# Two graph layers and attention on one core: who empties PSUM, who normalises, and a new order on every engine

## The diff under test

The self values of the first layer no longer leave PSUM by ScalarE with a later addition of the bias on GpSimd; one VectorE operation does both. The layer norms of x and of the residual sum are applied by ScalarE as Relu(x * rstd - mean * rstd); VectorE computes the 128x1 term -mean * rstd. The lists of all engines and the use of the eight PSUM banks are laid out anew.

```diff
-        u_ps = [banks[0][:, 0:128], banks[5][:, 0:128]]
-        expT_ps = banks[3][:, 0:128]
-        val_ps = [(banks[2], banks[7], banks[5]), (banks[1], banks[2], banks[6])]
-        ctx_ps = [banks[5], banks[1]]
-        q_ps, k_ps, v_ps = banks[7], banks[4], banks[5]
-        s_ps = [banks[7], banks[4], banks[0], banks[3]]
-        pv_ps = banks[6][:, 0:H * (HD + 1)]
-        wo_ps = banks[4][:, 0:D]
+        u_ps = [banks[3][:, 0:128], banks[3][:, 0:128]]
+        expT_ps = banks[0][:, 0:128]
+        val_ps = [(banks[3], banks[6], banks[5]), (banks[1], banks[2], banks[4])]
+        ctx_ps = [banks[0], banks[4]]
+        q_ps, k_ps, v_ps = banks[3], banks[1], banks[5]
+        s_ps = [banks[0], banks[7], banks[5], banks[6]]
+        pv_ps = banks[7][:, 0:H * (HD + 1)]
+        wo_ps = banks[2][:, 0:D]
...
             def rstd_of(s, g, var_made):
 
                 pool.wait_ge(var_made, g.done())
+                if s in (0, 3) and g.back(1).begun():
+                    pool.wait_ge(ln0_step[3] if s == 0 else res_step[4], g.back(1).done())
...
-            def self_bias(l, g):
-
-                pool.wait_ge(self_copied[l], g.done())
-                if g.back(1).begun():
-                    pool.wait_ge(ctx_made[l], g.back(1).done())
-                pool.tensor_tensor(self_val[l][:, :], self_raw[:, :], bias0_b[:, SELF, :], ALU.add).then_inc(self_made, 1)
...
+            def normalise(src, s, h, made, g):
+
+                act.wait_ge(mean_scaled[s // 3], g.done())
+                if g.back(1).begun():
+                    act.wait_ge(hT_lo_made[h], g.back(1).done())
+                act.activation(h_nat[h][:, :], src, ACT.Relu, bias=mean_scaled_neg[:, s // 3:s // 3 + 1],
+                               scale=rstd[s][:, :]).then_inc(made, 1)
...
-            def normalise(src, s, h, made, g):
+            def scaled_mean(s, normalised, g):
 
                 dve.wait_ge(rstd_made[s], g.done())
                 if g.back(1).begun():
-                    dve.wait_ge(hT_lo_made[h], g.back(1).done())
-                dve.tensor_scalar(h_nat[h][:, :], src, mean_var[s][:, 0:1], rstd[s][:, :], ALU.subtract,
-                                  ALU.mult).then_inc(made, 1)
+                    dve.wait_ge(normalised, g.back(1).done())
+                dve.tensor_scalar(mean_scaled_neg[:, s // 3:s // 3 + 1], mean_var[s][:, 0:1], rstd[s][:, :], -1.0, ALU.mult,
+                                  ALU.mult).then_inc(mean_scaled[s // 3], 1)
...
+            def self_copy(l, g):
+                dve.wait_ge(val_done[l][SELF], g.done())
+                dve.scalar_tensor_tensor(self_val[l][:, :], val_ps[l][SELF][:, 0:D], VAL_SCALE, bias0_b[:, SELF, :], ALU.mult,
+                                         ALU.add).then_inc(self_copied[l], 1)
```

More of the change, by code:

```diff
@@ L175, in two_gnn_blocks @@
         squares = [sb(f"squares{l}", [128, 1]) for l in range(L)]
-        square_junk = sb("square_junk", [128, D + 2])
+        square_junk = [sb(f"square_junk{l}", [128, D + 2]) for l in range(L)]
         sides = [sb(f"sides{l}", [128, 2, 128]) for l in range(L)]
         val = [sb(f"val{l}", [128, 2, D + 2]) for l in range(L)]
-        self_raw = sb("self_raw", [128, D])
         self_val = [sb(f"self_val{l}", [128, D]) for l in range(L)]
@@ L422, in step @@
                 if g5.exists():
[L423 to L428, removed]
                     turn_o(g5)
@@ L431, in step @@
                     turn_h(2, v_done, g3)
-                if g1.exists():
-                    turn_h(1, val_done[1][SELF], g1)
-                if g2.exists():
-                    load_x_again(g2)
+                if g4.exists():
+                    turn_probs(3, g4)
+                if t.exists():
+                    if not t.first():
+                        turn_h(0, val_done[0][SELF], t)
+                if g1.exists():
+                    load_x_again(g1)
+                if g4.exists():
+                    turn_probs(1, g4)
+                if g5.exists():
+                    store(g5)
                 if g4.exists():
                     turn_probs(0, g4)
-                if g5.exists():
-                    store(g5)
-            turn_h(0, val_done[0][RIGHT], Graph(0, 0, B - 1))
+                    turn_probs(2, g4)
+                if g1.exists():
+                    turn_h(1, u_done[1], g1)
+            turn_h(0, val_done[0][SELF], Graph(0, 0, B - 1))
             sp.wait_ge(bias_split, 1)
@@ L488, in scale_adj @@
                 if g.back(1).begun():
-                    pool.wait_ge(score_made[2], g.back(1).done())
+                    pool.wait_ge(score_made[0], g.back(1).done())
                 pool.tensor_tensor(adj_s[:, :], adj_late[:, g.parity, :], adj_scale.broadcast_to([128, 128]),
@@ L523, in step @@
                 g1, g2, g3, g4 = t.back(1), t.back(2), t.back(3), t.back(4)
-                if g4.exists():
-                    residual_and_bias(g4)
+                if g3.exists():
+                    rstd_of(3, g3, res_step[3])
                 if t.exists():
@@ L528, in step @@
                         rstd_of(0, t, ln0_step[2])
+                if g4.exists():
+                    probs_lo(3, g4)
                 if g3.exists():
-                    rstd_of(3, g3, res_step[3])
+                    scale_adj(g3)
+                if g4.exists():
+                    probs_lo(1, g4)
                 if g1.exists():
@@ L534, in step @@
                     probs_lo(0, g4)
+                    probs_lo(2, g4)
+                    v_lo_of(g4)
                 if g3.exists():
[L536 to L540, removed]
+                    residual_and_bias(g3)
                 if t.exists():
@@ L637, in self_copy @@
                 if g.back(1).begun():
-                    act.wait_ge(self_made if l == 0 else ctx_made[1], g.back(1).done())
-                act.activation((self_raw if l == 0 else self_val[1])[:, :], val_ps[l][SELF][:, 0:D], ACT.Copy,
+                    act.wait_ge(ctx_made[l], g.back(1).done())
+                act.activation(self_val[l][:, :], val_ps[l][SELF][:, 0:D], ACT.Copy,
                                scale=VAL_SCALE).then_inc(self_copied[l], 1)
+            def normalise(src, s, h, made, g):
[4 more added lines that the diff above has]
+                               scale=rstd[s][:, :]).then_inc(made, 1)
             def side_values(l, side, g):
@@ L679, in step @@
                 g1, g2, g3, g4, g5 = t.back(1), t.back(2), t.back(3), t.back(4), t.back(5)
+                if g4.exists():
+                    head_exps(3, g4)
+                    head_exps(1, g4)
+                if g5.exists():
+                    o_hi_of(g5)
+                if g3.exists():
+                    normalise(x1[:, :], 3, 2, res_step[4], g3)
+                if g2.exists():
+                    side_values(1, 0, g2)
+                if g3.exists():
+                    h_hi_of(2, res_step[4], g3)
+                if g4.exists():
+                    probs_hi(3, g4)
+                    probs_hi(1, g4)
+                    score_sums(2, g4)
+                if g2.exists():
+                    self_copy(1, g2)
+                if t.exists():
+                    if not t.first():
+                        normalise(x_in[:, t.parity, :], 0, 0, ln0_step[3], t)
+                if g2.exists():
+                    side_values(1, 1, g2)
                 if t.exists():
@@ L683, in step @@
                 if g2.exists():
-                    side_values(1, 1, g2)
                     graph_exp(1, g2)
[L686 to L689, removed]
+                if g1.exists():
+                    squares_of(0, g1)
                 if g4.exists():
                     head_exps(0, g4)
-                if g5.exists():
-                    o_hi_of(g5)
+                    v_hi_of(g4)
+                if g3.exists():
+                    qk_hi(0, g3)
                 if g4.exists():
                     probs_hi(0, g4)
-                if g2.exists():
-                    self_copy(1, g2)
+                    score_sums(3, g4)
+                if g3.exists():
+                    qk_hi(1, g3)
+                if g4.exists():
+                    probs_hi(2, g4)
                 if g1.exists():
                     h_hi_of(1, shifted[0], g1)
[L700 to L703, removed]
                 if t.exists():
-                    self_copy(0, t)
                     graph_exp(0, t)
-                if g4.exists():
-                    score_sums(0, g4)
                 if g2.exists():
@@ L711, in step @@
                 if g4.exists():
[L712 to L715, removed]
+                    score_sums(1, g4)
+                    score_sums(0, g4)
                 if g3.exists():
[L717 to L726, removed]
+                    head_exps(2, g3)
             for n in range(3 * L):
                 centre_weight(n)
+            normalise(x_in[:, 0, :], 0, 0, ln0_step[3], Graph(0, 0, B - 1))
             h_hi_of(0, ln0_step[3], Graph(0, 0, B - 1))
```

(208 more changed lines are left out.)

103 lines of the change are left out of this document (10 added, 93 removed).

## What the kernel has to compute

```python
def layer(h, params):                                   # run twice
    u = jnp.einsum('bid,bjd->bij', h, h) / temper
    a = jax.nn.softmax(u, axis=-1)
    delta = a * adjacency_matrix
    attn = delta / (jnp.sum(delta, axis=-1, keepdims=True) + 1e-10)
    hl = h @ wl.T + b_l;  hs = h @ ws.T + b_s;  hr = h @ wr.T + b_r
    ctx = (attn * upper) @ hl + diag(attn)[..., None] * hs + (attn * lower) @ hr
    o = (ctx - mean) / jnp.sqrt(var + LN_EPS) * g + beta
    return relu(o)
...
h = jnp.maximum(_layernorm(x, axis=-1), 0.0)
x = x + layer(layer(h))
h = jnp.maximum(_layernorm(x, axis=-1), 0.0)
x = x + attention(h, adj)      # 12 heads of 32, adj is added to the scores
```

## Baseline

| what | value |
|---|---|
| median time | 2743.86 us |
| profiled execution: time / span | 2747.11 us / 2745.4 us |
| TensorE busy | 2635.4 us (96%) |
| VectorE busy | 2611.7 us (95%) |
| ScalarE busy | 2008.1 us (73%) |
| GpSimd busy | 1310.9 us (48%) |
| TensorE idle until `DVE k_lo L914` | 17.7 us in 65 waits |
| granted clock of TensorE, 1400 to 1600 us | 1.00 |
| start of L1211 x4 in one graph and two graphs later | 1400.77 and 1441.80 us |
| L1211 x4 (weighing values), on the chain | 1.25 to 1.36 us |
| L1191 (value biases), on the chain | 0.18 us |
| nine matmuls of graph scores, timeline | 1404.30 to 1404.80 us |

### One profiled run, no edit

The page is one execution under the profiler, slowest core; times in us unless marked ns, Lnnn a source line. Parts: engine busy times, 40 slices in busy tenths (PEclk is TensorE's granted clock), DMA queues, the critical chain, the costliest instruction groups (busy, mean ns, idle before and its releaser), DMA issues.

```text
span 2745.4 us, 94663 instructions
## 1 busy us (share of the span) xinstructions
PE 2635.4 (96%) x29184; PEld 1815.0 (66%) x29184; DVE 2611.7 (95%) x9926; ACT 2008.1 (73%) x7623; POOL 1310.9 (48%) x1686
## 2 busy tenths in 40 slices
PE   1999999999999999999999999999999999999995
PEld 0566666666666666666666666666666666666663
DVE  6799999999999999999999999999999999999994
ACT  5477777777777777777777777777777777777775
POOL 1255455455455445454454454454454454454543
PEclk9999999999999999999999999999999999999997
DMA  4365555555455555455455455455555455555553
GB/s 132 62 110 118 109 109 118 107 111 117 106 113 117 105 112 119 103 116 115 104 115 116 106 116 113 106 115 113 106 118 111 107 120 109 107 119 110 106 111 73
DMA packets 917516, 301.99 MB, mean 110 GB/s; under 512 B 830563, under 2 KB 917478, under 8 KB 917478
## 3 DMA queue, kind: packets, MB, share of 16 engines
q1 hardware_dynamic: 916758, 301.51, 51.9%
q10 hardware_dynamic: 720, 0.01, 0.0%
HBM read 74.86 MB, written 25.17 MB: 36 GB/s over the span
## 4 chain that ended last, share of the span: by engine, by line
PE 94%; DVE 2%; issue 2%; DMA 1%; SPq 0%; POOL 0%; ACT 0%; DVEq 0%; POOLq 0%; ACTq 0%
PE bank L1174 26%; PE bank L1176 26%; PE bank L1175 26%; PE bank L1211 12%; PE bank L1237 3%; DVE k_lo L914 1%; PE bank L1204 1%; PE bank L1191 1%; DMA wm_raw<-in_w_mha 0%; DMA hT<-h_split 0%; DMA oT<-o_split 0%; POOL prob_hl L512 0%; DMA pT<-prob_hl 0%; DVE bounds L750 0%; SPq L398 0%
## 5 line engine op out<-in xcount | busy, mean ns | idle before, releaser
L1174 PE MATMUL bank<-wd_hi,hT 128*128 128x384 f16 x2304 | 754.7, 328 | 53.8 <-DMA hT<-h_split 53.8
L512 POOL TENSOR_TENSOR prob_hl<-prob,prob_hl 128x384 f16<-128x384 f32 x512 | 540.8, 1056 | 497.7 <-ACT prob_hl L664 497.4
L1175 PE MATMUL bank<-wd_lo,hT 128*128 128x384 f16 x2304 | 753.5, 327 | 0.0
L1176 PE MATMUL bank<-wd_hi,hT 128*128 128x384 f16 x2304 | 753.3, 327 | 0.0
L621 ACT ACTIVATE prob<-score_neg,shifted_top 128x128 f32<-128x128 f32 x1536 | 499.2, 388 | 112.5 <-DVE shifted_top L880 112.5
L933 DVE CUSTOM_DVE_ANT_0 score_neg<-bank,adj_s,scl 128x128 f32<-128x128 f32 x1536 | 454.3, 344 | 2.8 <-issue 2.5
L631 ACT ACTIVATE score_junk<-score_neg 128x128 f32<-128x128 f32 x1536 | 450.3, 297 | 0.0
L1174 PE MATMUL bank<-hT,wm_hi 128*128 128x128 f16 x2304 | 394.9, 220 | 0.0
L1175 PE MATMUL bank<-hT,wm_hi 128*128 128x128 f16 x2304 | 394.8, 220 | 0.0
L1176 PE MATMUL bank<-hT,wm_lo 128*128 128x128 f16 x2304 | 394.7, 220 | 0.0
L476 POOL TENSOR_TENSOR rstd<-var,half_neg 128x1 f32<-128x1 f32 x256 | 158.2, 618 | 492.1 <-DVE var L776 492.1
(11 more groups left out here) (164 smaller groups left out, 7271.7 us busy)
## 6 DMA issues: line engine op xcount, KB each, us to landing
x_in<-in_x SPq DMA_DIRECT2D x128, 192.0 KB, 2.5
x_res<-in_x SPq DMA_DIRECT2D x128, 192.0 KB, 2.7
out<-out_sb SPq DMA_DIRECT2D x128, 192.0 KB, 2.0
adj_in<-in_adj_turned SPq DMA_DIRECT2D x128, 64.5 KB, 2.0
adj_late<-in_adj SPq DMA_DIRECT2D x128, 64.0 KB
pT<-prob_hl SPq DMA_TRANSPOSE x512, 2.9
hT<-h_split SPq DMA_TRANSPOSE x384, 2.7
wd_raw<-in_w_digcn SPq DMA_DIRECT2D x6, 576.0 KB, 8.4
```

The lines of the kernel that those rows point to most:

```text
L512: pool.tensor_tensor(prob_hl[:, r, 1], prob[:, r], prob_hl[:, r, 0], ALU.subtract).then_inc(prob_lo_made[r], 1)
L1174: pe.matmul(out_ap, a_hi, b_hi, start=first, stop=False)
L1175: pe.matmul(out_ap, a_hi, b_lo, start=False, stop=False)
L1176: return pe.matmul(out_ap, a_lo, b_hi, start=False, stop=last)
```

## Expected

The prediction took TensorE to bound the steady state. Winning 17 us at the low part of k and 3 us of issue and small waits gave 2744 - 20 = 2724 us, range 2698 to 2766 us.

## Timing with the edit

New time over old: 1.0429, so slower.

The changed kernel takes 2861.12 us (median of four runs, 2860.59 to 2861.33) against 2743.8 us before: 1.0429 times the time before, 95% interval 1.0415 to 1.0444. The forecast was 2724 us with a range to 2766 us; it missed in direction and in size.

The account below looks back on a forecast made before the run.

Parts of the forecast that it names:

- the change can give back at most about 36 us there: TensorE's chain in the steady state: only 1.4% is not TensorE's, about 36 us over some 2600 us.
- 0.3 us more cover for the low part of k: TensorE between k projection and head scores: 1.3 + 0.50 us of work instead of 1.3 + 0.18 us.
- The 17 us themselves: TensorE before the head scores: 17 us won of the 17.7 us for which the low part of k held it.
- 10 us of doubt: Start and drain: depth of five graphs kept, nothing counted, 10 us of doubt either way.
- VectorE's balance, 0.94 us out and 0.95 us in: VectorE per graph: two normalisations go, two 128x1 operations and one eviction come; nothing gained by count.
- What VectorE gains from a quieter GpSimd: VectorE's operations beside GpSimd, which loses a 1.0 us addition: VectorE may gain some 0.1 to 0.3 us per graph.
- ScalarE gains about half a microsecond per graph and has room.: ScalarE's load: about half a microsecond more work per graph, for which it has room.
- The way to slower that was named: VectorE waiting for ScalarE in the layer-norm chain: 0.8 us per graph, 0.3 over its room, about 2782 us; slower: 0.25.

## Review

### Why the prediction was wrong

The main cause of the measured outcome: in its new order TensorE holds the head scores of every graph until GpSimd has made the low part of v of the graph before, and GpSimd makes it as the last of three operations, 0.95 us after TensorE is ready. With only that wait moved to the semaphore of the operation that really reads the bank last, the kernel took 2736.65 us instead of 2861.12 us: 124 us, more than the whole loss of 117 us.

- **TensorE bounds the steady state, and the change can give back at most about 36 us there.** Right for before (198.85 of 200 us busy). It says only what can be won; nothing in it bounds the loss.
- **"On TensorE, between the k projection and the head scores ... now 1.3 + 0.50 us stand there, 0.3 us more cover for the low part of k ... I take 17 us there."** This is the step that failed. The arithmetic on the low part of k was right: with the mended wait TensorE waits 1.4 us for it in the whole run, against 17.7 us before. But the low part of k was only one of six semaphores before the head scores, and the one that came last in the old order. In the new order v's low part comes last. TensorE's new list names it (`pe.wait_ge(v_lo_made, g4.done())` ahead of `head_scores`, where the old list guarded the bank of v with `v_made`), and GpSimd's new list puts it behind two operations of 0.9 to 1.2 us that themselves wait for ScalarE. Both were to be read before the result.
- **The size of the stall, worked out on one graph.** The path runs from the weighing of values over VectorE's sum, ScalarE's square, exponentials, the high parts of v, of q and of the first probabilities, one group of score sums, the high parts of k and of the second probabilities, and then over GpSimd's low parts of the second probabilities and of v. It starts at 1403.73 us and ends at 1411.14. TensorE has 6.46 us of work beside it, to 1410.19, and moves on at 1411.24. The difference is 1.05 us; the time per graph grew by 0.97 us.
- **The 17 us themselves.** Even with the mended wait a graph takes 20.453 us against 20.467 us before, 1.8 us in the run. The idle time before the head scores went, but TensorE's busy time rose by 11 us (2635.4 to 2646.4). The starts of its matmuls between 1200 and 1530 us show where. In the mended kernel the value biases and the head scores take 0.96 us together in every graph; before the change they took 0.77 us in a graph without a wait. The graph scores just ahead of the head scores take 0.60 us, against 0.50 us. The weighing of values and the transposition became 0.07 us shorter. So the new order of the same matmuls costs TensorE about 0.2 us per graph, and the wait it removes was worth as much in that stretch. The forecast put this at nothing; why these pieces take longer there was not tried. Most of the 10 us by which the mended kernel's span is shorter comes from the start (4.7 us) and the drain (3.4 us), for which the forecast counted nothing with 10 us of doubt.
- **VectorE's balance, 0.94 us out and 0.95 us in.** Right by operation. What VectorE gains from a quieter GpSimd was given as 0.1 to 0.3 us per graph, read from one addition of 1.13 us. VectorE's busy time fell by 238 us, 1.9 us per graph. Only 96 us of this, 0.75 us per graph, came with the two moves in the old order, and there that addition stayed at 1.12 us; the rest came with the new order. Three groups give most of it: the addition of the second layer's shift (1.13 to 0.55 us), the products with the exponentials (0.92 to 0.41 us), and the shifted maxima (0.34 to 0.16 us, four per graph). VectorE was not what TensorE waited for, so this bought nothing.
- **"ScalarE gains about half a microsecond per graph and has room."** Its busy time rose by 117 us, 0.91 us per graph: two normalisations of 0.70 us came and one copy of 0.48 us went. On VectorE a normalisation took 0.47 us. With the norms put back on VectorE the changed kernel took 2862.43 us, so in this order ScalarE's added work cost nothing.
- **The way to slower that was named, VectorE waiting for ScalarE's part of the layer norm, at 2782 us.** It exists, but elsewhere: with only the moves made in the old order the kernel took 2786.32 us, with 137.1 us of such waits. They reached TensorE through VectorE's read of the v projection, which stands right behind them. In the new order VectorE waits 88.7 us there, without loss: it has room, and the mended kernel takes the same time with the norms on either engine (2736.65 and 2736.25 us). So in the new order the move of the norms is harmless, and one wait of that order makes the kernel slow. What the move of the self values does alone was not tried.

### What to carry to other kernels

When an order is laid out anew, list for each operation of the bounding engine all the semaphores it waits for, and find for each where its producer stands in its own engine's new list; the one that came last before is no guide. A wait that guards a buffer should name the operation that reads that buffer last: a later link of the same chain is just as safe, costs nothing while it is early, and here cost 4.5% when it became late. When the profile calls a regular idle time "issue", look in the timeline for what ends just before it on any engine (0.10 us before, in this case).

### What the runs showed of the hardware

VectorE's operations on two SBUF tiles depend on what GpSimd does beside them. The same product of 128x256 took 0.42 us after the change and 1.11 us where GpSimd's low part of v was moved ahead; the same addition of 128x384 went from 0.55 to 0.91 us. Moving that one 0.9 us operation of GpSimd cost 39 us of the run. Which side loses differs: after the change the product began at 1407.76 us, 0.04 us after GpSimd's subtraction, and there it was the subtraction that took longer, 1.22 us against 0.91 us for the next one. The low part of q, with one input in PSUM, did not change: 0.55 and 0.54 us. The shifted maxima, 128x3 with one SBUF input, took 0.34 us before the change and 0.16 us after; what they ran beside was not tested apart. The Trainium skill, page "SBUF — State Buffer", section "Who interferes with whom", says that a VectorE instruction with two SBUF inputs contends with a GpSimd instruction that reads SBUF, and that the ports they share are an exclusive lock, so that the one issued later blocks until the first is done. The traces agree in kind: with the low part of v moved ahead, the product began 0.37 us after GpSimd's operation, took 1.13 us and ended 0.28 us after it. For the pair that began 0.04 us apart, it was GpSimd's operation that took longer, though its record starts first; no run here shows which of the two was issued first.

ScalarE took 0.70 us to apply the norm to 128x384 float32 values with a scale and a bias per partition, and 0.51 us for the Relu that writes the same number of values as float16; VectorE did the norm in 0.47 us. Why the first is longer was not tried.
